# Four graph layers on eight cores: k multiplied ahead of q, next inputs turned at attention's place, one output moved on ScalarE, weight chunks redistributed

## The chip, the cores and the metric

One Trainium2 chip; the kernel runs on 8 of its cores, each with its own eighth of the graphs, with no exchange between them. The metric is device time in microseconds (us) of the slowest core. Engines: PE (TensorE) multiplies and transposes, ACT (ScalarE), DVE (VectorE) and POOL (GpSimd) work on tiles elementwise, SP issues the DMAs. Each runs its own list of instructions in order; semaphores tie the lists together.

## The reference

For each of 128 graphs of 64 tokens with 384 features, with an adjacency matrix per graph:

```
x = layernorm(x + DIGCN(x))      # two layers: softmax(h h'/t) * adj, three weight matrices, layer norm, relu
x = layernorm(x + ATTN1(x))      # 12 heads, q, k, v, bias 2*adj, output matrix Wo
x = layernorm(x + ATTN2(x))      # 12 heads, q, k, v with biases, masked by adj, no output matrix
x = layernorm(x + REL(x))        # two layers: left and right products, masked exponentials, layer norm, relu
```

So six passes over the data (numbers 0 and 1 DIGCN, 2 and 3 attention, 4 and 5 relational). All is in float32; products with weights are made as three products of split operands (high and low part).

## The kernel before

A core holds 16 graphs as 8 pairs (tiles of 128 tokens by 384 features). One pass of one pair is an item; items 0 to 15 are DIGCN, 16 to 31 attention (24 to 31 its second layer), 32 to 47 relational. The order of all work is written out by hand: `over_steps` walks through steps, and each of three stages has a body called once a step with its own local step s; `item(k)` is the item that the stage began k steps ago. Attention begins at step 14 and relational at step 30, so that their local steps overlap the stage before. Below, "attention step 5" is s = 5 of the attention body, that is step 19.

In a full attention step PE transposes the probabilities of item(5) (L652), multiplies v of item(3) (L486), makes the scores of item(4) (L680), transposes the input of item(0) (`transpose_x`, L520), multiplies q in even or k in odd steps for two items at once (27 matmuls, `feature_major`, L486), mixes values with probabilities (`mix`, L697), and in the first attention layer projects with Wo and transposes the heads (L713). From local step 14 on `transpose_x` comes ahead of the scores. ACT in the same step: `keep_probs_t` (two copies, L930), weights' high parts (`take_weights`, L831), `finish` of an item leaving the stage (L854), the turned input's high part (`take_hi`, L814, and for DIGCN and relational items a plain copy, L819), two exponentials (L939), and `keep`, the copy of q (L950, with biases L954) or of k (L962 and L966, twice as much, once for each row parity). DVE adds biases and masks to the scores, takes maxima, makes the low part of the turned input (`take_lo`, L1052), divides the mixed heads (`divide`: L1317, L1332) and makes weights' low parts (L1060). POOL subtracts the maxima (L1593), adds residuals (L1606, L1618) and makes layer norm scales (L1494 to L1500).

What ties them near the change: the scores of an item wait for k, q, and the copies of the item before's transposed probabilities (L930). `take_hi` of a relational item n from 36 on waits for `u_ready` of n - 4, the product L766, since it overwrites that item's buffers. An output of DIGCN, item 15, is finished in the DIGCN body of step 19, ahead of the attention body of that step, and waits there for a scale from POOL. Weights come by SP's one queue into three rotating buffers; matrix m may be loaded when the low part of matrix m - 3 is made. `SPLIT_AT` says in which local step the three chunks of each matrix are split, `LOAD_AT` when each is loaded. SP also issues the spreading of v (L424), which waits for a mix.

## Time and profile before

| | |
|---|---|
| time, median of 3 runs | 386.07 us (385.86 to 387.28) |
| the profiled execution | 387.16 us |
| its span, slowest core (core 0) | 385.4 us (all cores 382.9 to 385.4) |
| mean granted TensorE clock | 0.983 to 0.987 of full speed |
| busy on core 0: PE | 357.6 us, 93% |
| busy: DVE, POOL, ACT | 265.6, 214.4, 210.0 us |
| DMA engines' mean share, queue q1 | 23.7% |

The span runs from a core's first to its last instruction. The profiled execution's own time is 1.8 us above its span, and 1.1 us above the median of the runs. A busy PE means that a matmul was in flight, not that it ran at its peak. The trace gives behind an instruction the idle time of its engine just before it, and the instruction that ended it.

### The profile page before, as it was taken

The numbers are of one execution on the slowest core, as the hardware profiler recorded it, in microseconds if no ns is written. First come the engines' busy times: TensorE is split into PE (matmuls) and PEld (weight loads), VectorE is DVE, ScalarE is ACT, GpSimd is POOL, SyncE is SP. The second block draws the span as 40 slices with busy tenths as digits, with TensorE's granted clock in tenths as the row PEclk, the third lists the DMA queues.
The fourth block names the chain that finished last, engine by engine and source line by source line (L and its number), as shares of the span: only waits on it lengthen the run. The fifth ranks groups of instructions, "written<-read, shape, count | busy, mean of one in ns | idle before, by whom it ended". The sixth has DMA issues, their size and how long they took to land.

```text
span 385.4 us, 9369 instructions; the slowest of 8 cores (382.9 to 385.4 us)
## 1 busy us (share of the span) xinstructions
PE 357.6 (93%) x3206; PEld 318.2 (83%) x3206; DVE 265.6 (69%) x738; ACT 210.0 (54%) x464; POOL 214.4 (56%) x413
## 2 busy tenths in 40 slices
PE   7898999999999889999999998988999999999960
PEld 4787898989899778999999997977899898989840
DVE  2558888889997877877776786554465664557584
ACT  3655585757663754545465755465555545363422
POOL 7045545466766532444455666666374554657775
PEclk9999999999999999999999999999999999999985
DMA  7971405222203113113121311423122000001102
GB/s 185 218 249 18 95 8 126 71 65 51 66 3 71 40 31 88 27 41 93 26 82 26 88 26 40 106 69 86 51 52 52 9 12 11 12 13 48 37 21 82
DMA packets 21119, 24.04 MB, mean 62 GB/s; under 512 B 11344, under 2 KB 18000, under 8 KB 21072
## 3 DMA queue, kind: packets, MB, share of 16 engines
q1 hardware_dynamic: 21072, 23.44, 23.7%
q8 instruction: 26, 0.43, 0.5%
q14 instruction: 21, 0.17, 0.2%
HBM read 18.62 MB, written 1.57 MB: 52 GB/s over the span
## 4 chain that ended last, share of the span: by engine, by line
PE 84%; ACT 3%; POOL 3%; DVE 3%; issue 3%; DMA 2%; SPq 1%; POOLq 0%; ACTq 0%; DVEq 0%
PE bank L486 59%; PE bank L520 4%; PE bank L565 3%; PE bank L766 3%; PE bank L680 3%; PE bank L697 3%; PE bank L569 3%; DMA w_raw<-in_weights 2%; PE bank L652 2%; PE bank L581 1%; ACT hidden_or_k L966 1%; ACT attn_work L930 1%; PE bank L544 1%; PE bank L713 1%; POOL zln L1497 1%
## 5 line engine op out<-in xcount | busy, mean ns | idle before, releaser
L486 PE MATMUL bank<-w_hi,xt_hi 128*128 128x384 f32 x240 | 86.8, 362 | 1.6 <-DVE w_lo L1067 1.4
L486 PE MATMUL bank<-xt_hi,w_hi 128*128 128x256 f32 x288 | 82.9, 288 | 0.0
L486 PE MATMUL bank<-w_hi,xt_lo 128*128 128x384 f32 x240 | 80.7, 336 | 0.0
L486 PE MATMUL bank<-w_lo,xt_hi 128*128 128x384 f32 x240 | 80.5, 336 | 0.0
L486 PE MATMUL bank<-xt_lo,w_hi 128*128 128x256 f32 x288 | 79.8, 277 | 0.0
L486 PE MATMUL bank<-xt_hi,w_lo 128*128 128x256 f32 x288 | 79.7, 277 | 0.0
L1052 DVE TENSOR_TENSOR xt_lo<-bank,xt_hi 128x384 fp32r<-128x384 f32 x48 | 26.6, 554 | 51.2 <-ACT whole_inputs L819 37.6
L486 PEld LDWEIGHTS bank<-xt_hi,w_hi 128*128 128x128 f32 x288 | 54.1, 188 | 3.2 <-issue 3.1
L1540 POOL TENSOR_TENSOR attn_work<-attn_work,vec 128x384 f32<-128x384 f32 x32 | 32.5, 1039 | 43.2 <-ACT attn_work L882 43.2
L486 PEld LDWEIGHTS bank<-xt_lo,w_hi 128*128 128x128 f32 x288 | 54.1, 188 | 0.0
L486 PEld LDWEIGHTS bank<-xt_hi,w_lo 128*128 128x128 f32 x288 | 54.1, 188 | 0.0
L486 PEld LDWEIGHTS bank<-w_hi,xt_hi 128*128 128x128 f32 x240 | 45.2, 188 | 5.4 <-DVE w_lo L1067 2.4
L486 PEld LDWEIGHTS bank<-w_lo,xt_hi 128*128 128x128 f32 x240 | 45.4, 189 | 0.0
L486 PEld LDWEIGHTS bank<-w_hi,xt_lo 128*128 128x128 f32 x240 | 45.1, 188 | 0.0
L1593 POOL TENSOR_TENSOR attn_work<-attn_work,top 128x384 f32<-128x384 f32 x32 | 26.6, 832 | 24.3 <-DVE top L1300 22.5
L882 ACT ACTIVATE attn_work<-bank 64x384 f32<-64x384 f32 x64 | 31.1, 485 | 11.6 <-PE bank L486 9.5
L939 ACT ACTIVATE attn_work<-attn_work 128x384 f32<-128x384 f32 x32 | 16.7, 524 | 33.9 <-POOL attn_work L1593 33.9
L1627 POOL TENSOR_TENSOR graph_work<-graph_work,vec 128x384 f32<-128x384 f32 x16 | 16.0, 1001 | 31.0 <-ACT graph_work L1028 31.0
L1494 POOL TENSOR_SCALAR zln<-zmv 128x1 f32<-128x1 f32 x32 | 8.3, 260 | 42.9 <-DVE zmv L1155 41.8
L854 ACT ACTIVATE normed<-z,zln 128x384 f32<-128x384 f32 x31 | 22.0, 710 | 17.2 <-POOL zln L1500 17.1
L814 ACT ACTIVATE xt_hi<-bank 128x384 fp32r<-128x384 f32 x48 | 23.5, 491 | 13.7 <-PE bank L520 13.2
L1060 DVE TENSOR_TENSOR w_lo<-w_raw,w_hi 128x384 fp32r<-128x384 f32 x48 | 27.4, 597 | 0.0
(138 smaller groups left out, 769.1 us busy)
## 6 DMA issues: line engine op xcount, KB each, us to landing
w_raw<-in_weights SPq DMA_DIRECT2D x18, 576.0 KB, 4.9
v_in<-v_kept_tile SPq DMA_DIRECT2D x64, 49.5 KB, 2.0
vec<-in_vectors SPq DMA_DIRECT2D x6, 288.0 KB, 4.7
normed<-in_x SPq DMA_DIRECT2D x8, 192.0 KB, 9.1
edges<-in_adj SPq DMA_DIRECT2D x48, 32.0 KB, 1.7
out<-normed SPq DMA_DIRECT2D x8, 192.0 KB, 1.9
vec<-in_vectors SPq DMA_DIRECT2D x2, 480.0 KB, 6.7
vec<-in_vectors SPq DMA_DIRECT2D x4, 192.0 KB, 5.9
```

The lines of the kernel that those rows point to most:

```text
L486: last = nc.tensor.matmul(outp, l(c), r(c), start=(c == 0 and k == 0), stop=(c == C - 1 and k == 2))
L520: last = nc.tensor.transpose(turned(n)[:, c * P:(c + 1) * P], source(n)[:, c * P:(c + 1) * P], ident[:, :])
L565: last = nc.tensor.matmul(bank[halves[g], ctx_bank(n), 0:D], delta2[:, b, halves[g]], values[:, b, g * D:(g + 1) * D], start=True, stop=True)
L814: nc.scalar.activation(xt_hi[:, n % 4].rearrange("p c i -> p (c i)"), turned(n), ACT.Copy).then_inc(xt_hi_ready.sem, 1)
L854: nc.scalar.activation(target(n), z_of(n), ACT.Identity, bias=zln[:, n % 2, 2:3], scale=zln[:, n % 2, 1:2]).then_inc(fin_ready.sem, 1)
L882: last = nc.scalar.activation(values[to, n % 2, g * D:(g + 1) * D], bank[halves[g], side_bank(n, m), 0:D], ACT.Copy)
L939: nc.scalar.activation(probs[:, 2 * first:2 * end], shifted[:, 2 * first:2 * end], ACT.Exp, scale=SCALE[n // PAIRS]).then_inc(probs_ready[ ...
L1052: nc.vector.tensor_tensor(xt_lo[:, n % 4].rearrange("p c i -> p (c i)"), turned(n), xt_hi[:, n % 4].rearrange("p c i -> p (c i)").bitcast( ...
L1060: nc.vector.tensor_tensor(w_lo[:, w, c], w_raw[:, m % RAW, c], w_hi[:, w, c].bitcast(fp32), ALU.subtract).then_inc(weights_lo, 1)
L1540: nc.gpsimd.tensor_tensor(both, both, vec[:, n // PAIRS % 2, g], ALU.add).then_inc(sides_kept[g].sem, 1)
L1593: nc.gpsimd.tensor_tensor(shifted[:, slots], scores[:, slots], top[:, n % 2, slots].unsqueeze(2).broadcast_to([P, count, N]), ALU.subtract ...
L1627: nc.gpsimd.tensor_tensor(lin_values[:, n % 2], lin_values[:, n % 2], vec[:, n // PAIRS % 2, 0], ALU.add).then_inc(lin_kept.sem, 1)
```

## The change

Four edits. First, the attention stage multiplies k in even steps and q in odd ones; k now uses the accumulator area that q had, and the other way round. k's copy is cut into its two halves: one at the old place behind the exponentials of the even step, the other in the next step behind `keep_probs_t`. Second, the inputs of relational items 32 to 38 are turned in the attention bodies of the same steps (attention steps 16 to 22), on PE, ACT and DVE. Third, item 15 is finished behind `keep_probs_t` of attention step 5, and in that step `mix` is called ahead of the last 9 of the 27 matmuls of q. Fourth, Wo is loaded and split first of the four matrices of attention's first layer, two steps earlier than any was, and the splitting of the second layer's matrices is spread over attention steps 5 to 9 in place of 4 to 6.

```diff
-    SPLIT_AT = {1: ((4, 4, 5), (5, 6, 6), (6, 7, 7)), 2: ((9, 9, 9), (10, 11, 12), (13, 14, 15), (17, 17, 18)),
-                3: ((4,) * C, (5,) * C, (6,) * C), 4: ((12,) * C, (13,) * C, (14,) * C),
+    SPLIT_AT = {1: ((4, 4, 5), (5, 6, 6), (6, 7, 7)), 2: ((8, 8, 8), (9, 9, 9), (10, 11, 12), (13, 14, 15)),
+                3: ((5, 6, 6), (7, 7, 8), (8, 9, 9)), 4: ((12,) * C, (13,) * C, (14,) * C),
                 5: ((4, 5, 6), (6, 7, 8), (8, 9, 9))}
 
-    LOAD_AT = {1: (0, 2, 4), 2: (0, 1, 2, 3), 3: (0, 2, 5), 4: (0, 2, 4), 5: (0, 2, 4)}
+    FIRST_OF = {2: 3}
+    LOAD_AT = {1: (0, 2, 4), 2: (-2, 0, 1, 2), 3: (0, 2, 5), 4: (0, 2, 4), 5: (0, 2, 4)}
...
+        def next_input(s, item):
+
+            return item(0) if s < RUN else RUN + s
+
+        def own_input(s, item):
+
+            return item(0) if s >= LAG[ATTN] else None
...
+        def qk_batch_at(s, item):
+
+            return 1 - s % 2, item(2 + s % 2)
...
+        def order_of(p):
+
+            first = FIRST_OF.get(p)
+            rest = [k for k in range(MATS[p][1]) if k != first]
+            return rest if first is None else [first, *rest]
...
-                    if item(0) is not None:
-                        transpose_x(item(0))
+                    transpose_x(next_input(s, item))
...
-                    m, n = batch_at(s, item)
+                    m, n = qk_batch_at(s, item)
                     if n is not None:
                         pe.wait_ge(*xt_lo_ready.upto(n + 1))
                         if n % PAIRS == 0:
-                            weights_split(n // PAIRS, m)
-
-                        if m == 1:
-                            pe.wait_ge(*qk_kept[0].upto(n + 1))
-                        elif qk_kept[1].has(n - 1):
-                            pe.wait_ge(*qk_kept[1].upto(n - 1))
+                            weights_split(n // PAIRS, 1)
+
+                        if m == 0:
+                            pe.wait_ge(*qk_kept[1].upto(n + 1))
+                        elif qk_kept[0].has(n - 1):
+                            pe.wait_ge(*qk_kept[0].upto(n - 1))
                         else:
                             pe.wait_ge(*logits_ready.upto(n - 1))
-                        if m == 1 and ctx_summed.has(n - 1):
+                        if m == 0 and ctx_summed.has(n - 1):
                             pe.wait_ge(*ctx_summed.upto(n - 1))
-                        feature_major(TWO_AT[m], n, m).then_inc(qk_ready[m].sem, 2)
+                        if item(5) != RUN:
+                            feature_major(TWO_AT[1 - m], n, m).then_inc(qk_ready[m].sem, 2)
+                        else:
+                            feature_major(TWO_AT[1 - m], n, m, range(C - 1))
                     if item(5) is not None:
                         mix(item(5))
+                    if item(5) == RUN:
+                        feature_major(TWO_AT[1 - m], n, m, (C - 1,)).then_inc(qk_ready[m].sem, 2)
...
-                    if p >= 2:
+                    if p >= 2 and order_of(p)[k] < MATS[p - 2][1]:
...
-                    if item(4) is not None:
+                    if item(4) is not None and item(4) < RUN - 1:
...
+                def keep_k(n, r):
+
+                    buf = n // 2 % 2
+                    act.wait_ge(*qk_ready[1].upto(n + 1))
+                    act.wait_ge(*xt_ready.upto(PAIRS + PAIRS // 2 - 1 if buf == 0 else RUN - 1))
+                    act.wait_ge(k_rows_ready, 1)
+                    of = flat_bank[:, TWO_AT[0]:TWO_AT[0] + 2 * D].rearrange("p (c x n) -> p c x n", c=C, n=N)
+                    if n // PAIRS == 2:
+                        last = nc.scalar.activation(k_in[:, buf, :, :, r], of, ACT.Identity,
+                                                    scale=pair_rows[:, r:r + 1])
+                    else:
+                        for c in range(C):
+                            last = nc.scalar.activation(k_in[:, buf, c, :, r], of[:, c], ACT.Identity,
+                                                        bias=k_bias_rows[:, r, c:c + 1],
+                                                        scale=pair_rows[:, r:r + 1])
+                    last.then_inc(qk_kept[1].sem, 1)
...
+                    if item(5) == RUN:
+                        finish(RUN - 1)
+                    m, n = qk_batch_at(s, item)
+                    if m == 0 and n is not None:
+                        keep_k(n, 1)
                     take_weights(split_at(1, s))
                     if item(7) is not None:
                         finish(item(7))
-                    if item(0) is not None:
-                        take_hi(item(0))
+                    take_hi(next_input(s, item))
                     if item(4) is not None:
                         exponentials_of_heads(item(4))
-                    m, n = batch_at(s, item)
                     if n is not None:
-                        keep(n, m)
+                        if m == 1:
+                            keep_k(n, 0)
+                        else:
+                            keep_q(n)
...
-                    if item(0) is not None:
-                        take_lo(item(0))
+                    take_lo(next_input(s, item))
```

Line numbers after the change are some 25 to 40 higher. How the instructions stand now at the places that the prediction speaks of:

ACT, step 19 and the start of step 20 (attention step 5: `normed<-z,zln` is the finishing of item 15, `attn_work<-bank` the copies of item 16's transposed probabilities, `hidden_or_k` is k, `inputs` the turned heads). Before:

```order
L950 ACTIVATE q_in<-bank 128x768
L854 ACTIVATE normed<-z,zln 128x384
L930 ACTIVATE attn_work<-bank 128x384 x2
L831 ACTIVATE w_hi<-w_raw 128x1152
L814 ACTIVATE xt_hi<-bank 128x384
L939 ACTIVATE attn_work<-attn_work 128x384 x2
L962 ACTIVATE hidden_or_k<-bank,pair_rows 128x12x64 x2
L975 ACTIVATE inputs<-bank 128x384
L930 ACTIVATE attn_work<-bank 128x384 x2
```

The change:

```order
L995 ACTIVATE hidden_or_k<-bank,pair_rows 128x12x64
L960 ACTIVATE attn_work<-bank 128x384 x2
L884 ACTIVATE normed<-z,zln 128x384
L995 ACTIVATE hidden_or_k<-bank,pair_rows 128x12x64
L861 ACTIVATE w_hi<-w_raw 128x1152
L844 ACTIVATE xt_hi<-bank 128x384
L969 ACTIVATE attn_work<-attn_work 128x384 x2
L979 ACTIVATE q_in<-bank 128x768
L1008 ACTIVATE inputs<-bank 128x384
L960 ACTIVATE attn_work<-bank 128x384 x2
```

q's copy has gone behind the exponentials of this step, the copies of the transposed probabilities stand ahead of item 15's finishing, and one half of k follows that.

ACT, attention steps 19 and 20 (steps 33 and 34, the end of the stage; `attn_work<-attn_work` the exponentials of item 31, `m_kept` is the relational stage's left and right product, `graph_work<-bank 128x384` its values, `graph_work<-graph_work` its first exponential). Before:

```order
L930 ACTIVATE attn_work<-bank 128x384 x2
L854 ACTIVATE normed<-z,zln 128x384
L939 ACTIVATE attn_work<-attn_work 128x384 x2
L1016 ACTIVATE m_kept<-bank 128x768
L814 ACTIVATE xt_hi<-bank 128x384
L819 ACTIVATE whole_inputs<-bank 128x384
L1028 ACTIVATE graph_work<-bank 128x384
L930 ACTIVATE attn_work<-bank 128x384 x2
L854 ACTIVATE normed<-z,zln 128x384
L871 ACTIVATE graph_work<-graph_work 128x64
```

The change:

```order
L960 ACTIVATE attn_work<-bank 128x384 x2
L884 ACTIVATE normed<-z,zln 128x384
L844 ACTIVATE xt_hi<-bank 128x384
L849 ACTIVATE whole_inputs<-bank 128x384
L969 ACTIVATE attn_work<-attn_work 128x384 x2
L1055 ACTIVATE m_kept<-bank 128x768
L1067 ACTIVATE graph_work<-bank 128x384
L960 ACTIVATE attn_work<-bank 128x384 x2
L884 ACTIVATE normed<-z,zln 128x384
L844 ACTIVATE xt_hi<-bank 128x384
L849 ACTIVATE whole_inputs<-bank 128x384
L901 ACTIVATE graph_work<-graph_work 128x64
```

The pair `xt_hi`, `whole_inputs` of item 35 has gone from behind `m_kept` to ahead of the exponentials; that of item 36, which stood further down, now stands ahead of the first relational exponential.

DVE, step 34 (attention step 20, then the relational body: `heads` of item 31, `graph_work` the masked logits of item 32). Before:

```order
L1317 RECIPROCAL hinv<-bank 128x12
L1332 TENSOR_TENSOR heads<-bank,hinv 128x384
L1380 TENSOR_TENSOR graph_work<-bank,graph_work 128x128
L1386 TENSOR_TENSOR graph_work<-graph_work 128x64
L1082 TENSOR_TENSOR graph_work<-graph_work,edges 128x64
L1083 ISA graph_work,dsum<-graph_work,edges 128x64
L1083 ISA dsum 128x1
L1098 TENSOR_SCALAR denom<-dsum 128x1
L1052 TENSOR_TENSOR xt_lo<-bank,xt_hi 128x384
```

The change:

```order
L1091 TENSOR_TENSOR xt_lo<-bank,xt_hi 128x384
L1356 RECIPROCAL hinv<-bank 128x12
L1371 TENSOR_TENSOR heads<-bank,hinv 128x384
L1418 TENSOR_TENSOR graph_work<-bank,graph_work 128x128
L1424 TENSOR_TENSOR graph_work<-graph_work 128x64
L1121 TENSOR_TENSOR graph_work<-graph_work,edges 128x64
L1122 ISA graph_work,dsum<-graph_work,edges 128x64
L1122 ISA dsum 128x1
L1137 TENSOR_SCALAR denom<-dsum 128x1
```

The low part of the turned input of item 36 has gone from behind the mask (its old row is `xt_lo` near the end) to ahead of the reciprocal.

## Rows read from the trace of the kernel before

**Rows 1.** Busy time by stretch: us, each engine busy (xinstructions), granted clock, DMA share, GB/s
```profile
35.00:118.00 83.00, 82.78 (x603) 73.95 (x602) 71.89 (x241) 54.54 (x132) 49.05 (x83) 1.00 0.26 60
118.00:160.00 42.00, 38.20 (x410) 34.60 (x408) 33.21 (x69) 22.52 (x39) 18.95 (x32) 1.00 0.18 50
160.00:226.00 66.00, 65.91 (x716) 61.28 (x712) 47.74 (x105) 37.56 (x73) 32.56 (x59) 1.00 0.21 56
226.00:273.00 47.00, 41.40 (x530) 38.10 (x530) 26.20 (x57) 27.22 (x59) 30.32 (x58) 1.00 0.25 66
```

**Rows 2.** Timeline, PE, 126 to 153: start, us, engine, line, tiles [idle before]
```profile
126.88 0.89 PE L680 MATMUL bank<-hidden_or_k,q_in 64*64 64x128 f32 x24 [0.32 <-ACT hidden_or_k L962]
...
135.24 0.89 PE L680 MATMUL bank<-hidden_or_k,q_in 64*64 64x128 f32 x24 [1.54 <-ACT attn_work L930]
...
141.77 0.55 PE L713 MATMUL bank<-ident,heads 128*128 128x128 f32 x3 [1.25 <-DVE heads L1332]
...
152.23 0.55 PE L713 MATMUL bank<-ident,heads 128*128 128x128 f32 x3 [0.70 <-DVE heads L1332]
```

**Rows 3.** Timeline, ACT, 125 to 149
```profile
125.04 1.70 ACT L962 ACTIVATE hidden_or_k<-bank,pair_rows 128x768 f32<-128x768 f32 x2 [2.59 <-PE bank L486]
...
131.44 0.79 ACT L950 ACTIVATE q_in<-bank 128x768 f32<-128x768 f32 x1
133.63 0.71 ACT L854 ACTIVATE normed<-z,zln 128x384 f32<-128x384 f32 x1 [1.40 <-POOL zln L1500]
134.24 0.85 ACT L930 ACTIVATE attn_work<-bank 128x384 f32<-128x384 f32 x2
...
148.04 1.17 ACT L831 ACTIVATE w_hi<-w_raw 128x1152 fp32r<-128x1152 f32 x1 [4.42 <-issue]
```

**Rows 4.** The chain that ended last, one batch of q or k
```profile
165.84 3.08 PE bank L486 x27
```

**Rows 5.** Timeline, POOL, 139.75
```profile
139.75 1.01 POOL L1606 TENSOR_TENSOR y<-normed,vec 128x384 f32<-128x384 f32 x1
```

**Rows 6.** Timeline, DVE, 139 and 151
```profile
139.76 1.03 DVE L1311 TENSOR_SCALAR nonzero<-biggest 128x12 f32<-128x12 f32 x1
...
151.07 0.17 DVE L1311 TENSOR_SCALAR nonzero<-biggest 128x12 f32<-128x12 f32 x1
```

**Rows 7.** Timeline, PE, 238 to 272
```profile
238.70 0.89 PE L680 MATMUL bank<-hidden_or_k,q_in 64*64 64x128 f32 x24 [1.47 <-ACT attn_work L930]
...
255.69 0.89 PE L680 MATMUL bank<-hidden_or_k,q_in 64*64 64x128 f32 x24 [1.64 <-ACT attn_work L930]
...
260.65 0.49 PE L520 MATMUL bank<-ident,normed 128*128 128x128 f32 x3
...
263.40 0.89 PE L680 MATMUL bank<-hidden_or_k,q_in 64*64 64x128 f32 x24 [1.60 <-ACT attn_work L930]
...
271.86 0.93 PE L697 MATMUL bank<-v_in,attn_work 128*64 128x66 f32 x24 [0.89 <-ACT attn_work L930]
```

**Rows 8.** Timeline, ACT, 234 to 263
```profile
234.97 2.83 ACT L966 ACTIVATE hidden_or_k<-bank,k_bias_rows,pair_rows 128x256 f32<-128x256 f32 x6
...
261.62 0.48 ACT L814 ACTIVATE xt_hi<-bank 128x384 fp32r<-128x384 f32 x1
...
262.36 0.89 ACT L930 ACTIVATE attn_work<-bank 128x384 f32<-128x384 f32 x2
```

**Rows 9.** Timeline, PE, 272 to 277
```profile
272.59 0.85 PE L766 MATMUL bank<-m_kept,whole_inputs 128*64 128x128 f32 x12
...
276.55 0.27 PE L544 MATMUL bank<-ident,graph_work 128*128 128x128 f32 x1
```

**Rows 10.** Timeline, DVE, 272 to 279
```profile
272.82 0.23 DVE L1317 RECIPROCAL hinv<-bank 128x12 f32<-128x12 f32 x1 [1.39 <-PE bank L697]
...
275.57 0.07 DVE L1083 DVE_READ_ACCUMULATOR2_ANT dsum<- 128x1 f32 x1
...
278.88 0.56 DVE L1052 TENSOR_TENSOR xt_lo<-bank,xt_hi 128x384 fp32r<-128x384 f32 x1 [3.04 <-ACT whole_inputs L819]
```

More of the change, by code:

```diff
@@ L385, in load_matrix @@
                     sp.wait_ge(weights_lo, C * (m - RAW + 1))
-                sp.dma_start(w_raw[:, m % RAW], weights[m]).then_inc(weights_in[m % RAW], 16)
+                p, k = matrix_of(m)
+                sp.dma_start(w_raw[:, m % RAW], weights[MATS[p][0] + k]).then_inc(weights_in[m % RAW], 16)
             def load_vectors(p):
@@ L400, in prefetch @@
                     return
-                if t in LOAD_AT[p + 1]:
-                    load_matrix(MATS[p + 1][0] + LOAD_AT[p + 1].index(t))
+                for q, at in ((p + 1, t), (p + 2, t - PAIRS)):
+                    if at in LOAD_AT.get(q, ()):
+                        load_matrix(MATS[q][0] + LOAD_AT[q].index(at))
                 if t == (5 if p in GRAPH else 7):
@@ L496, in token_major, with feature_major @@
                              lambda c: w_hi[:, w, c], lambda c: w_lo[:, w, c], C * m if n == 0 else None)
-            def feature_major(at, n, m):
+            def feature_major(at, n, m, chunks=range(C)):
                 w, xs = 4 * (n // PAIRS % 2) + m, n % 4
-                for k in range(C):
+                for k in chunks:
                     cols = slice(k * P, (k + 1) * P)
@@ L786, in body @@
                         else:
-                            pe.wait_ge(*qk_kept[1].upto(first - 1))
+                            pe.wait_ge(*qk_kept[0].upto(first - 1))
                         feature_major(TWO_AT[m], first, m).then_inc(m_ready[m].sem, 2)
@@ L792, in body @@
                         transpose_delta(n)
-                    if item(0) is not None:
+                    if own_input(s, item) is not None:
                         transpose_x(item(0))
@@ L837, in take_chunks @@
                     act.wait_ge(weights_in[m % RAW], 16 * (m // RAW + 1 - (m % RAW == 0)))
-                    if p >= 2:
+                    if p >= 2 and order_of(p)[k] < MATS[p - 2][1]:
                         act.wait_ge(*weights_read(p - 2))
-                    nc.scalar.activation(w_hi[:, p % 2 * 4 + k, c], w_raw[:, m % RAW, c], ACT.Copy
+                    nc.scalar.activation(w_hi[:, p % 2 * 4 + order_of(p)[k], c], w_raw[:, m % RAW, c], ACT.Copy
                                          ).then_inc(weights_hi, 1)
@@ L940, in exponentials_of_heads, with keep_q @@
                                              ACT.Exp, scale=SCALE[n // PAIRS]).then_inc(probs_ready[k].sem, 1)
[L942 to L944 removed]
+                def keep_q(n):
+                    act.wait_ge(*qk_ready[0].upto(n + 1))
                     act.wait_ge(small_in, 32)
[L946 to L969 removed]
@@ new lines, in keep_q @@
+                    of = flat_bank[:, TWO_AT[1]:TWO_AT[1] + 2 * D]
+                    to = q_in[:, n // 2 % 2].rearrange("p c j i -> p (c j i)")
+                    if n // PAIRS == 2:
+                        last = nc.scalar.activation(to, of, ACT.Copy)
+                    else:
+                        for c in range(C):
+                            part = slice(c * 2 * P, (c + 1) * 2 * P)
+                            last = nc.scalar.activation(to[:, part], of[:, part], ACT.Identity,
+                                                        bias=bias_col[:, 0, c:c + 1])
@@ new lines, in keep_q @@
+                    last.then_inc(qk_kept[0].sem, 2)
+                def keep_k(n, r):
[4 more added lines that the diff above has]
+                    of = flat_bank[:, TWO_AT[0]:TWO_AT[0] + 2 * D].rearrange("p (c x n) -> p c x n", c=C, n=N)
+                    if n // PAIRS == 2:
+                        last = nc.scalar.activation(k_in[:, buf, :, :, r], of, ACT.Identity,
+                                                    scale=pair_rows[:, r:r + 1])
+                    else:
+                        for c in range(C):
+                            last = nc.scalar.activation(k_in[:, buf, c, :, r], of[:, c], ACT.Identity,
+                                                        bias=k_bias_rows[:, r, c:c + 1],
+                                                        scale=pair_rows[:, r:r + 1])
+                    last.then_inc(qk_kept[1].sem, 1)
@@ L1020, in body @@
                         take_delta_t(n)
-                    if item(0) is not None:
+                    if own_input(s, item) is not None:
                         take_hi(item(0))
@@ L1346, in body @@
                         keep_scores(item(4))
-                    if item(0) is not None:
-                        take_lo(item(0))
+                    take_lo(next_input(s, item))
                     if item(4) is not None and item(4) // PAIRS == 2:
@@ L1417, in body @@
                         z_aggregate(ended)
-                    if item(0) is not None:
+                    if own_input(s, item) is not None:
                         take_lo(item(0))
```

34 lines of the change are left out of this document (6 added, 28 removed).

## Prediction, made before the changed kernel ran

> **What bounds the kernel now.** I read the page's busy shares first, then the busy times by stretch, then PE's own waits in the timeline. PE works 357.6 of 385.4 us, so the time can fall only where PE stands still, or if its work shrinks, and the change leaves every matmul as it is. The stretches say where PE stands still [rows 1]. Between 35 and 118 us (DIGCN) it misses 0.22 us, between 160 and 226 (full attention steps) 0.09. Two stretches are left: 118 to 160, the beginning of attention, with 42.00 - 38.20 = 3.80 us, and 226 to 273, its end, with 47.00 - 41.40 = 5.60 us. The granted clock is 1.00 in all of them, the 2.4 GHz level, so no term of the clock enters. The lead-in and the last 20 us are not touched.
>
> Each stretch consists of four waits, which the timeline names. At the beginning [rows 2]: 0.32 for k's copy, 1.54 for the transposed probabilities of item 16, 1.25 and 0.70 for the divided heads of items 16 and 17; together 3.81. At the end [rows 7]: 1.47, 1.64 and 1.60 ahead of the scores of items 28, 30, 31, and 0.89 ahead of the last mix; together 5.60. So 9.4 us are the most that the change can win: 376.7 us.
>
> **The change, part by part.**
>
> Step 18, 0.32 us. k's copy of 1.70 us starts at 125.04, behind PE's last matmul of the batch, and ends when PE already waits [rows 3, 2]. Now q comes last, and its copy takes 0.79 [rows 3]: 125.83, ahead of 126.56, when PE arrives. Gain 0.32. The first half of k lies a step earlier.
>
> Step 19, scores of item 17, 1.54 us. ACT stands 1.40 us in item 15's finishing, which waits for POOL's scale, and only then copies the probabilities [rows 3]. PE is ready at 135.24 - 1.54 = 133.70. With the copies first, they start when the half of k is done (it stands where q's 0.79 us ended at 132.23; half of 1.70 is 0.85, so 132.3) and take 0.85: 133.15. Gain 1.54. What is late next: finishing then runs from 133.6 to 134.35 and the second half of k to 135.2, while PE wants to begin q at 133.70 + 0.89 + 0.49 = 135.1 at the latest, 134.8 at the earliest [rows 2, 7]. Up to 0.4 us of new wait, but it does not count, because of the next term.
>
> Step 19, heads of item 16, 1.25 us. Moving `mix` ahead of 9 of the 27 matmuls gives PE 3.08 / 3 = 1.03 us to do [rows 4] while DVE divides. But DVE is not free then. Its comparison `nonzero` took 1.03 us at 139.76 and 0.17 in the next step [rows 6], and POOL had begun a two-input add of 1.01 us at 139.75 [rows 5]; the comparison ended with it. Both chains start from the scores (135.24): POOL's add 4.51 us behind, DVE's comparison 4.52. Neither is moved against the scores by the change. If the 0.86 us recur, the heads are ready 141.77 - 135.24 = 6.53 us behind the scores' start as before, and this wait keeps its length whatever PE does in between: gain 0. If not, the gain is 0.86. I take 0, because the order of the two has one cause in both kernels; and the new wait of the last paragraph lies inside these 6.53 us. The Trainium skill (SBUF — State Buffer, section Who interferes with whom) says that a DVE instruction in a two-port mode and a GpSimd instruction use one pair of ports, that the one that starts first keeps it for its whole length, and that the other blocks. By that rule the sum is the one with 0; without it, reading 1.03 as an accident, it would be 0.86 us shorter. The trace agrees with it at this place.
>
> Step 20, heads of item 17, 0.70 us. ACT waited 4.42 us until 148.04 for a matrix of the second attention layer, and everything behind it, the turned input and with it DVE's division, came late [rows 3, 2]. That matrix is now split two steps later and the one before it much earlier. Gain 0.70.
>
> Beginning: 0.32 + 1.54 + 0 + 0.70 = 2.56.
>
> Attention steps 16 and 18, 1.47 and 1.64 us. Both waits are for the copies of probabilities that stand behind k's six copies, 2.83 us from 234.97 on [rows 8, 7]. Now half of it stands there at most: q has as many elements as half of k, so 2.83 / 2 = 1.42. The copies start 1.41 us sooner. At 238.70 the remaining 0.06 is covered by the turning of item 32, which now precedes the scores (PE 0.49 busy, some 0.4 of its own [rows 7]); at 255.69 the two copies of the turned input, 262.36 - 261.62 = 0.74 us of ACT [rows 8], are also gone from between. Gain 1.47 + 1.64 = 3.11.
>
> Attention step 19, 1.60 us. The chain is: last matmul of the batch, `m_kept`, the two copies of the turned input, the copies of probabilities, scores. Only the two copies go: 0.74 gained, 0.86 remain. Attention step 20, 0.89 us: the chain runs from the relational values over their copy to the probabilities and is not shortened, but the turning of item 36 falls into the wait: 0.4 gained.
>
> What is moved comes back in step 34. ACT's `take_hi` of item 36 waits for `u_ready` of item 32, that is for L766, which PE does only behind the mix: 272.59 + 0.85 = 273.44 [rows 9]. Before, `take_hi` stood behind the relational exponential, DVE's low part even behind the mask. Now DVE's order is low part, reciprocal, heads, logits, mask. So: 273.44, plus 0.74 for ACT's first copy and the start of its second (0.9 to its end), plus 0.56 for the low part [rows 10], gives 274.9. The reciprocal stood at 272.82 and the mask ended 275.64, 2.82 us later [rows 10]; now 277.75. PE wants to transpose it at 276.55 [rows 9]. New wait 1.2 us, where 0.9 us of slack were. Bounds: 0.3, if those 2.82 us hold one blocked instruction as in [rows 5, 6], which then runs free (0.86 less), and 1.5, if the waits between the engines come on top as 0.1 each. I take 1.2, as the rows give it. Items 37 and 38 wait in the same way but land before DVE gets to them.
>
> End: 3.11 + 0.74 + 0.4 - 1.2 = 3.05.
>
> Work at no cost. Wo's splitting goes to step 8: three copies on ACT and, in step 9, three subtractions of 0.56 on DVE. PE misses 0.22 us in the whole of DIGCN, with DVE 71.89 of 83 us busy [rows 1]. So 13% of DVE's time is free, 0.9 us in a step (13 of them in 83 us, 6.4 each), and 1.7 us are gone in two steps; if that cover fails, it costs 1.7 - 0.9 = 0.8 us once. The second half of k in odd steps stands behind the probabilities, where ACT has 66 - 37.56 us free in 66 [rows 1]. SP's load of Wo moves past two loads of edges, which are waited for by nobody for a step.
>
> Sum: 2.56 + 3.05 = 5.6 us. The profiled execution would go from 387.16 to 381.5; it lies 1.1 above the median of the runs, whose 386.07 becomes **380.5**. For this kernel about 0.5%, 1.9 us, can be told from no change.
>
> **Rivals.**
>
> 1. The port is missed or the new wait is small: POOL's add and the comparison no longer meet (0.86 more), the logits come in time (0.9 more). For it: the meeting hangs on 0.01 us. Against: it is the same in both chains. 377.9 to 379.6.
>
> 2. Only part of the waits goes, because another releaser stands close behind: POOL's subtraction and the exponentials start only with the scores, and at 238.70 q's copy leaves no margin but the turning. If each of the two waits at 238.70 and 255.69 keeps half, and 0.8 us appear in DIGCN, the gain is 5.6 - 1.6 - 0.8 = 3.2: 382.9. Taken as 381.2 to 384.1.
>
> 3. The change does not do what it says: the freed time is given back step by step until the end, as PE's list is in order and the relational stage begins with DVE late. Gain under 1.9: 384.2 to 388.
>
> 4. Slower. In each of seven odd attention steps (5 to 17) PE cannot begin q until ACT has copied k's second half, which was not so before. The half is 0.85 us, with biases 1.42, and between the scores' start and q lie 0.89 + 0.49 us. It decides when the copy ends over 1.1 us behind q's place in all seven: 7 x 1.07 = 7.5, less 5.6, gives 388.0 and more. Against it: in full steps the probabilities are copied long before the scores [rows 1].
>
> **How the numbers follow.** Forecast (379.6 to 381.2) 0.50, rival 1 0.20, rival 2 0.18, rival 3 0.07, rival 4 0.05. The range 378.0 to 383.4 takes in the bounds of the two disputed terms, and most of rival 2. Faster by over 0.5%: 0.88, within it 0.07, slower 0.05.
>
> **What the new profile would show.** Right: PE misses about 1.2 us around item 16's heads and nothing at the three other places of the beginning; the comparison beside POOL's add lasts about 1 us again; no wait ahead of the scores of items 28 and 30, under 1 us ahead of item 31's; a new wait of about 1.2 us for the mask at the relational transposition in step 34, with ACT's `xt_hi` waiting for L766. Wrong: a wait for k ahead of q in odd steps, a wait in DIGCN, or DVE's division ahead of where I put it.

## The result, and the profile after

The changed kernel takes 380.95 us (median of 4 runs, 380.75 to 383.56), the kernel before 386.23 in the same comparison: ratio 0.987, 95% interval 0.985 to 0.989. The profiled execution took 380.75 us with spans of 378.1 to 379.0 by core.

The time is that of the slowest core, and one or two cores of the eight are often 1 to 3 us behind (where I followed such a core, from its first weight matrices on, below). So I compare kernels by a second number too: the median of a run's eight spans, averaged over its runs. It is 378.6 us for the changed kernel (378.55 to 378.8 in four runs) and lay between 383.3 and 384.1 in every run of the kernel before. The gain by it is 5.0 us. In five of the experiments below, as in some executions of the kernel before, one run fell in a slower state, with a granted clock of 0.81 to 0.95 on the cores of one die; times and spans are of the other runs.

The stretches of [rows 1] in the kernel after, core 1, which is its slowest (us, busy time of PE, its weight loads, DVE, ACT and POOL, granted clock, DMA share, GB/s):

```profile
35.00:118.00 83.00, 82.67 (x604) 73.86 (x603) 72.93 (x238) 55.09 (x132) 50.28 (x85) 1.00 0.27 62
118.00:160.00 42.00, 40.98 (x426) 37.49 (x425) 31.90 (x67) 22.65 (x40) 17.50 (x31) 1.00 0.19 52
160.00:226.00 66.00, 65.91 (x729) 61.08 (x727) 50.27 (x109) 39.38 (x77) 36.63 (x64) 1.00 0.21 54
226.00:273.00 47.00, 44.54 (x536) 40.91 (x534) 26.67 (x63) 27.12 (x60) 29.19 (x56) 1.00 0.29 68
```

PE now misses 1.02 us at the beginning of attention, where it missed 3.80, and 2.46 at its end, where it missed 5.60. DIGCN, with Wo's splitting added, misses 0.33 (0.22 before). Where the rest stands, PE's timeline of the same core says (start, busy, tiles, and in brackets the idle time ahead with its releaser):

```profile
132.49 0.89 PE L706 MATMUL bank<-hidden_or_k,q_in 64*64 64x128 f32 x24
...
139.03 0.55 PE L739 MATMUL bank<-ident,heads 128*128 128x128 f32 x3 [1.02 <-DVE heads L1371]
...
256.17 0.89 PE L706 MATMUL bank<-hidden_or_k,q_in 64*64 64x128 f32 x24 [0.83 <-ACT attn_work L960]
...
264.30 0.92 PE L723 MATMUL bank<-v_in,attn_work 128*64 128x66 f32 x24 [0.56 <-ACT attn_work L960]
...
270.21 0.33 PE L570 MATMUL bank<-ident,graph_work 128*128 128x128 f32 x1 [1.06 <-DVE dsum L1122]
```

The four brackets are all the waits that are left from 118 us on to the tail: 3.47 us against 9.41 in [rows 2, 7]. The first row has no bracket: the wait of 1.54 ahead of the scores of item 17 is gone. Behind it the comparison `nonzero` lies beside POOL's add again, as in [rows 5, 6]:

```profile
136.04 0.94 DVE L1345 TENSOR_REDUCE biggest<-attn_work 128x12 f32<-128x768 f32 x1
137.02 1.03 DVE L1350 TENSOR_SCALAR nonzero<-biggest 128x12 f32<-128x12 f32 x1
137.96 0.22 DVE L1356 RECIPROCAL hinv<-bank 128x12 f32<-128x12 f32 x1
```
```profile
137.01 1.01 POOL L1644 TENSOR_TENSOR y<-normed,vec 128x384 f32<-128x384 f32 x1
```

The wait for the mask in step 34 is new. DVE's timeline there shows the order that the prediction described: low part, reciprocal, heads, logits, mask.

```profile
266.88 0.56 DVE L1091 TENSOR_TENSOR xt_lo<-bank,xt_hi 128x384 fp32r<-128x384 f32 x1 [4.37 <-ACT whole_inputs L849]
267.35 0.22 DVE L1356 RECIPROCAL hinv<-bank 128x12 f32<-128x12 f32 x1
...
268.40 0.94 DVE L1424 TENSOR_TENSOR graph_work<-graph_work 128x64 f32<-128x64 f32 x1
269.66 0.35 DVE L1121 TENSOR_TENSOR graph_work<-graph_work,edges 128x64 f32<-128x64 f32 x1 [0.32 <-ACT graph_work L901]
```

DVE stands 4.37 us for ACT's copy, though the mix that its reciprocal needs had ended at 265.2. Behind it the logits take 0.94 us, beside an add of POOL:

```profile
268.25 1.01 POOL L1656 TENSOR_TENSOR z<-heads,normed 128x384 f32<-128x384 f32 x1 [2.58 <-DVE heads L1371]
```

### The profile page after: what moved, and what is told of

Same layout as the page of the kernel before. It is cut to its first block, busy times and chain, and to the rows that moved or that the text cites. A ratio compares the mean times of both kernels' runs of the same rounds, so it can differ in the third digit from the quotient of the medians.

```text
span 379.0 us, 9366 instructions; the slowest of 8 cores (378.1 to 379.0 us)
## 1 busy us (share of the span) xinstructions
PE 358.0 (94%) x3206; PEld 318.9 (84%) x3206; DVE 266.3 (70%) x738; ACT 210.2 (55%) x464; POOL 214.6 (57%) x413
## 4 chain that ended last, share of the span: by engine, by line
PE 88%; DVE 3%; POOL 2%; DMA 2%; issue 2%; ACT 1%; SPq 1%; POOLq 0%; DVEq 0%; ACTq 0%
PE bank L512 62%; PE bank L546 4%; PE bank L706 3%; PE bank L591 3%; PE bank L723 3%; PE bank L796 3%; PE bank L595 3%; PE bank L678 3%; DMA w_raw<-in_weights 2%; PE bank L607 1%; PE bank L570 1%; PE bank L739 1%; POOL zln L1535 1%; POOL ln L1570 0%; ACT attn_work L960 0%
```

## The experiments

Twelve kernels, each against the kernel before on the same chip. They ran in four groups, in which the spans of the kernel before average 383.6 to 383.8, so spans of different groups compare within about 0.2 us. Each kernel undoes or adds one or two things in the changed kernel; "span" is the averaged median of the eight spans, 378.6 for the changed kernel itself.

| kernel | time, us | ratio to before, 95% | span, us |
|---|---|---|---|
| 1 mix behind | 381.83 | 0.985 to 0.990 | 378.55 |
| 2 add later | 379.92 | 0.981 to 0.986 | 377.75 |
| 3 both | 381.50 | 0.985 to 0.989 | 378.6 |
| 4 finishing back | 383.01 | 0.988 to 0.994 | 379.5 |
| 5 weights back | 381.89 | 0.986 to 0.990 | 379.3 |
| 6 weights and finishing back | 383.66 | 0.990 to 0.994 | 380.95 |
| 7 turning back | 381.70 | 0.985 to 0.990 | 378.9 |
| 8 k and q back | 383.83 | 0.991 to 0.995 | 380.65 |
| 9 late on ACT and DVE | 381.10 | 0.982 to 0.988 | 378.7 |
| 10 late on all three | 380.06 | 0.979 to 0.985 | 377.45 |
| 11 late on ACT and DVE, add later | 380.42 | 0.981 to 0.986 | 378.0 |
| 12 late on all three, add later | 379.68 | 0.980 to 0.985 | 376.7 |

**1 to 3: what binds item 16's heads.** The edits (1 the first, 2 the second, 3 both):

```
-  mid-batch: mix(item(5)) between q's chunks 0, 1 and chunk 2   (item 16)
+  feature_major(...) whole, then mix(item(5))

+  if heads_ready.has(n - 1):
+      pool.wait_ge(*heads_ready.upto(n - 1))
   nc.gpsimd.tensor_tensor(y[:, n % 2], residual_of(n), vec[:, 0, 1], ALU.add)
```

> The changed kernel with one edit undone: in attention step 5 `mix` of item 16 stands behind all 27 matmuls of q again, not ahead of the last 9. Theory: the heads of item 16 are bound by DVE's comparison, which lies beside POOL's add until 138.05 us, and the mix, which would then end at about 137.8, is still in time for the reciprocal. PE's wait ahead of the heads' transposition stays 1.0 us, heads 6.5 us behind the scores, and the time stays 380.9 within 0.2. Rival: the move of `mix` is what gave its share of the gain, so the mix comes 1.03 us later, the wait grows from 1.02 to 2.05 us and the time to 382.0.

> The changed kernel with POOL's add of the residual and Wo's bias (y, 1.01 us) held back until the heads of the item before are divided, so that it no longer lies beside DVE's comparison. Theory: the comparison takes 0.17 us in place of 1.03, the reciprocal starts at about 137.2 us, the heads are ready 0.86 us sooner and PE's wait of 1.02 us ahead of their transposition shrinks to about 0.16; the time goes down by 0.86 to 380.1. Rival: the 1.03 us are the comparison's own wait for something else, or the heads are bound by the mix; then nothing changes, 380.9, and the wait stays 1.0.

> Both edits at once: POOL's add held back as in the run before, and `mix` of item 16 behind all 27 matmuls. Theory: without the comparison's wait it is the mix that binds. It ends at about 137.8 us, reciprocal, product and heads take another 1.1, and PE's wait is 0.9 us: 0.1 us less than in the changed kernel, so 380.8, while the two edits apart give 380.9 and 380.1. So the move of `mix` is worth 0.7 us only where the add is out of the way. Rival (each edit has a worth of its own, whatever the other): the sum of the two, 1.03 - 0.86, wait 1.2 us, 381.1.

From the scores' start to the heads' transposition it took, on the same core 1 in each: 6.54 us in the changed kernel (6.53 in the one before), 6.55 with the mix behind, 5.69 with the add later, 6.42 with both. Kernel 2, PE, and of kernel 3 the same row:

```profile
131.88 0.89 PE L706 MATMUL bank<-hidden_or_k,q_in 64*64 64x128 f32 x24
...
137.57 0.55 PE L739 MATMUL bank<-ident,heads 128*128 128x128 f32 x3 [0.16 <-DVE heads L1371]
```
```profile
138.77 0.55 PE L739 MATMUL bank<-ident,heads 128*128 128x128 f32 x3 [1.14 <-DVE heads L1366]
```

So the theory holds (0.1 us less than in the changed kernel was expected of kernel 3, 6.42 came), and the two edits are not additive: the earlier mix is worth nothing beside the locked comparison and 0.73 us without it; the later add is worth 0.85 with the earlier mix, 0.13 without. In kernel 2 the comparison took 0.17 us again (core 3):

```profile
137.26 0.17 DVE L1350 TENSOR_SCALAR nonzero<-biggest 128x12 f32<-128x12 f32 x1
```

The idle times missed: with the mix behind, PE's wait is 1.25 us, not 1.0, for the same 6.55, and with both edits it is 1.14, not 0.9, nearer to the rival's 1.2. PE's own way from the scores to the heads is 5.30 us with the mix behind and 5.52 with it inside the batch. Of these 0.22, I estimate from the starts of the matmuls (5.22 and 5.37 us until the next could start) that 0.15 is the broken batch; the rest lies in how the last matmul's end is counted. It is hidden in the wait.

The time of kernel 1 (381.83, against 380.95) is the rival's 382.0, but nothing else of the rival is there: the wait is 1.25 where it wanted 2.05, and the span is the changed kernel's. This shows why I read spans: in the profiled execution six of its cores lie at 378.4 to 378.7, one at 379.4, and core 2, at 380.4, fell behind from 9 us on, in front of everything that was edited. PE on core 1 and on core 2 of that kernel:

```profile
8.84 0.44 PE L512 MATMUL bank<-w_hi,xt_hi 128*128 128x384 f32 x1 [0.47 <-DVE w_lo L1101]
```
```profile
9.73 0.45 PE L512 MATMUL bank<-w_hi,xt_hi 128*128 128x384 f32 x1 [1.28 <-DVE w_lo L1101]
```

The wait is half of what core 2 loses. At 11.81 us it is 0.90 behind core 1, at 33.12 it is 1.90 behind, with no further wait of its own between; but from 13 to 15 us its granted clock is 0.50, the 1.2 GHz level, and core 1's is 1.00. Before the clock fell, PE had stood 1.28 us and then 0.85 for a copy of ACT. The slowest core of kernel 4's profiled execution (core 4, 381.7 us) shows the same: a wait of 1.92 us until 10.29, 0.85 more until 12.37, and a clock of 0.50 from 13 to 15.

**4 to 6: who made the 1.54 us ahead of the scores of item 17.** The edits (4 the first, 5 the second, 6 both):

```
-  if item(4) is not None and item(4) < RUN - 1: finish(item(4))     # DIGCN
+  if item(4) is not None: finish(item(4))
-  if item(5) == RUN: finish(RUN - 1)                                # attention

   SPLIT_AT, FIRST_OF and LOAD_AT of matrices 2 and 3 as in the kernel before
```

> The changed kernel with item 15's finishing on ACT at its old place, at the end of DIGCN's last step and ahead of the copies of item 16's probabilities. Theory: ACT stands still again until POOL's scale is there (about 131.8 us), so the copies start at 132.5 in place of 131.1, and PE waits about 1.5 us ahead of the scores of item 17: 382.4. The second half of k then also comes later, but behind the same wait. Rival: k's and q's new order has already made room on ACT at this place (q's copy is 0.79 us where k's was 1.70), and PE waits 0.6 us or less: 381.5 or below.

> The changed kernel with the weight matrices loaded and split at their old steps. Theory: at the scores of item 17 nothing returns, because item 15's finishing no longer stands ahead of the copies of the probabilities; the matrix of the second attention layer is late on some cores only, where 0.7 us of wait ahead of item 17's heads come back. Spans 378.6 to 379.3 by core, time 380.9 to 381.7. Rival: the four subtractions of DVE and the two copies of ACT that are back in steps 18 and 19 delay the probabilities by themselves, and 0.5 us or more of wait stand ahead of the scores of item 17 on every core: 381.5 or more on all of them.

> Both edits undone together: item 15's finishing ahead of the copies of the probabilities, and the weights split at their old steps. With the finishing alone the wait ahead of the scores of item 17 was 0.73 us, not the 1.54 of the kernel before, and POOL's three small operations for item 15's scale took 0.22, 0.57 and 0.26 us, where in the kernel before, beside four subtractions of DVE, they took 0.59, 0.73 and 0.53. Theory: these subtractions slow POOL by 0.8 us, and with both edits undone the three operations take 1.85 us again and the wait is 1.5 us, though the weights alone bring none. Spans 380.1 (380.8 where the matrix is late), time 382.5. Rival: the 0.8 us came from k's and q's old order; then the wait stays 0.7 us and POOL's operations are short: 381.7.

With the finishing back alone PE waited 0.73 us on all cores, half of what I expected and just above the rival's bound. With both back it waited 1.54, and with the weights alone back nothing stood at this place. So each of the two edits shortens this wait by itself: the later finishing by all of it, whatever the weights, and the weights by 0.8 of it. POOL's three operations for item 15's scale, with the finishing back (core 1) and with both back (core 2), and beside the latter DVE:

```profile
130.23 0.22 POOL L1530 TENSOR_SCALAR zln<-zmv 128x1 f32<-128x1 f32 x1
130.53 0.57 POOL L1533 TENSOR_TENSOR zln<-zln,minus_half 128x1 f32<-128x1 f32 x1
131.21 0.26 POOL L1536 TENSOR_SCALAR zln<-zmv,zln 128x1 f32<-128x1 f32 x1
```
```profile
130.44 0.59 POOL L1530 TENSOR_SCALAR zln<-zmv 128x1 f32<-128x1 f32 x1
131.11 0.73 POOL L1533 TENSOR_TENSOR zln<-zln,minus_half 128x1 f32<-128x1 f32 x1
131.96 0.53 POOL L1536 TENSOR_SCALAR zln<-zmv,zln 128x1 f32<-128x1 f32 x1
```
```profile
130.40 1.96 DVE L1097 TENSOR_TENSOR w_lo<-w_raw,w_hi 128x384 fp32r<-128x384 f32 x4
```

Beside four subtractions in a row the three take 0.37, 0.16 and 0.27 us more, 0.80 together, and the subtractions keep their 0.49 us each. 0.73 + 0.80 = 1.53 is the wait. The Trainium skill (SBUF — State Buffer, section Who interferes with whom) says that a DVE instruction with both inputs in SBUF contends with a GpSimd instruction that reads SBUF; these subtractions are of that kind, and the rows agree.

With the weights back (kernel 5) two other waits stand on all cores, of the sort that my fourth rival described: PE cannot begin q until the second half of k is copied. Ahead of the first ACT has weights to copy (0.93 us at 118.83); ahead of the second it has item 15's finishing, which waits for POOL's slowed scale (core 1, PE and ACT):

```profile
120.80 0.36 PE L512 MATMUL bank<-xt_hi,w_hi 128*128 128x256 f32 x1 [0.52 <-ACT hidden_or_k L995]
134.00 0.36 PE L512 MATMUL bank<-xt_hi,w_hi 128*128 128x256 f32 x1 [0.27 <-ACT hidden_or_k L995]
138.91 0.55 PE L739 MATMUL bank<-ident,heads 128*128 128x128 f32 x3 [0.46 <-DVE heads L1371]
```
```profile
132.36 0.71 ACT L884 ACTIVATE normed<-z,zln 128x384 f32<-128x384 f32 x1 [0.54 <-POOL zln L1538]
132.97 0.88 ACT L995 ACTIVATE hidden_or_k<-bank,pair_rows 128x768 f32<-128x768 f32 x1
```

The second is swallowed by the heads' wait, which shrinks to 0.46: from the scores of item 17 to their transposition it takes 6.55 us as before. The first counts, and by more than its idle time: from the turning ahead of it to the scores of item 16 PE takes 5.82 us (core 1), in the changed kernel 5.07. The turning and the batch's first matmul in the changed kernel, and the turning in kernel 5:

```profile
120.67 0.49 PE L546 MATMUL bank<-ident,normed 128*128 128x128 f32 x3
120.92 0.37 PE L512 MATMUL bank<-xt_hi,w_hi 128*128 128x256 f32 x1
```
```profile
119.79 0.49 PE L546 MATMUL bank<-ident,normed 128*128 128x128 f32 x3
```

Without a wait the batch begins 0.25 us behind the turning's start, 0.24 before the turning's end; idle time counts only from that end. 0.52 + 0.24 = 0.76. These 0.75 us are the whole of the 0.7 that the spans grew. Kernel 6 fits as well: 378.6 + 0.75 + 1.54 = 380.9, measured 380.95; I had expected 380.1, without the wait at 121 us. For the same wait kernel 5's time, 381.89, lies above my range and in the rival's, whose mechanism did not come. The late matrix itself showed as idle time on two of kernel 5's eight cores: 0.49 us ahead of item 17's heads on core 3, 0.17 on core 6.

**7 and 8: the turning, and k and q.** The edits:

```
7  next_input: return item(0);  own_input: return item(0)
8  qk_batch_at: return s % 2, item(2 + s % 2);  q in TWO_AT[0], k in TWO_AT[1],
   both keep_k(n, 0) and keep_k(n, 1) at the end of odd steps
```

> The changed kernel with the turning of items 32 to 38 back at the relational stage's place, on PE, ACT and DVE. Theory: it gave back most of what it won. At the end of attention the waits become 0.06 and 0.23 us ahead of the scores of items 28 and 30 (what q's shorter copy leaves of 1.47 and 1.64), and 1.60 and 0.89 as before; together 2.8 us. In the changed kernel they are 0.83, 0.56 and the new wait for the mask of 1.06, together 2.45. So the spans grow by only 0.3 us and the time is 381.3. Rival: the new wait of 1.06 us does not come from the turning but from DVE's work in step 34, and stays; then the end costs 3.8 us, the time is 382.3.

> The changed kernel with q multiplied in even steps and k in odd ones again, both copies of k behind one another. Theory: k's copy of 1.70 us costs 0.32 us ahead of the scores of item 16, nothing at item 17's, and at the end 1.47 - 0.4 = 1.1 ahead of the scores of item 28 and 1.64 - 0.74 = 0.9 ahead of item 30's, in place of nothing. Sum 2.3 us: the spans go from 378.6 to 380.9, the time to 383.2. Rival: with the input turned early most of k's copy is covered, and the order of k and q is worth the 0.32 us and little else: 381.3 to 381.9.

The turning is worth 0.3 us by the spans, the number that I expected, but in part by luck. Its 1.06 us for the mask vanish with it. Items 28 and 30 wait for nothing, and item 29's step has 0.74 us that were in no list, again k's second half ahead of q (kernel 7, core 2):

```profile
241.07 0.89 PE L706 MATMUL bank<-hidden_or_k,q_in 64*64 64x128 f32 x24 [0.26 <-ACT attn_work L961]
242.44 0.36 PE L512 MATMUL bank<-xt_hi,w_hi 128*128 128x256 f32 x1 [0.48 <-ACT hidden_or_k L1000]
...
256.84 0.89 PE L706 MATMUL bank<-hidden_or_k,q_in 64*64 64x128 f32 x24 [1.60 <-ACT attn_work L961]
...
265.30 0.92 PE L723 MATMUL bank<-v_in,attn_work 128*64 128x66 f32 x24 [0.89 <-ACT attn_work L961]
```

Together 3.23 us of wait, where I had listed 2.8 and the changed kernel has 2.45. The spans grow by less than these 0.78, since the changed kernel loses 0.4 us behind attention beyond its listed waits (below, under 9 to 12).

So the new order of k and q needs the early turning: it takes ACT's two copies of the turned input (0.74 us) from between the halves of k.

Undoing k and q costs 2.0 us of span. The waits are (core 2) 0.31 ahead of the scores of item 16, 1.13 of item 28 and 0.46 of item 30. The last I expected at 0.9; PE's turning covers 0.4 us there too, which I had counted for item 28 alone.

```profile
234.97 0.89 PE L706 MATMUL bank<-hidden_or_k,q_in 64*64 64x128 f32 x24 [1.13 <-ACT attn_work L960]
...
250.90 0.89 PE L706 MATMUL bank<-hidden_or_k,q_in 64*64 64x128 f32 x24 [0.46 <-ACT attn_work L960]
```

**9 to 12: the new wait, and what is left to win.** The edits, with LATE = 36 (9 takes late on ACT and DVE; 10 turns late on PE as well; 11 and 12 add kernel 2's wait of POOL to 9 and 10):

```
   attention:   if next_input(s, item) < LATE: take_hi / take_lo / transpose_x
   relational:  if item(0) is not None and item(0) >= LATE: the same
```

> The changed kernel, but the two copies of ACT and the subtraction of DVE that take items 36, 37 and 38 from the turning bank stand at the relational stage's place again; PE's turning of them stays ahead of the mix. Theory: the new wait of 1.06 us for the mask in step 34 comes from DVE's in-order queue, where the low part of item 36, late by the relational product of item 32, holds up reciprocal, heads and logits. With the low part behind the mask, DVE divides right behind the mix (about 265.1 us) and the mask is there by 267.5, PE wants it at 269.15: the wait is gone, those of 0.83 and 0.56 stay. Spans 377.6 in place of 378.6, time 380.0. Rival: the low part is then late itself, for the relational values of item 36 two steps on, or the wait is for the exponential behind ACT's other work; then 0.5 us or more come back and the spans stay at 378.1 or above.

> As the run before, but PE turns items 36 to 38 at the relational stage's place too. Theory: PE's turning of item 36 is what filled 0.3 to 0.4 us of the wait ahead of attention's last mix, so that wait grows from 0.56 to 0.9 us, as it was in the kernel before, and the mask's wait is gone too: spans 378.0, time 380.3. Rival: what shortened that wait was ACT's copies of the turned input, gone from ahead of the probabilities; then it stays 0.56, and the spans are 377.6.

> Both repairs of the changed kernel together: POOL's add held back until the heads of the item before are divided (0.85 us by the run of that edit alone), and the taking of items 36 to 38 at the relational stage's place (1.0 us by theory). They lie 130 us apart on the path and share no instruction, so they should add: spans 376.7 in place of 378.6, time 379.1, faster than both kernels. Rival: one of them uses slack that the other needs, and the sum is under 1.3 us: spans 377.3 or above.

> Both repairs of the changed kernel together: POOL's add held back until the heads of the item before are divided, and items 36 to 38 turned and taken at the relational stage's place on PE, ACT and DVE alike. Theory: the two lie 130 us apart and share no instruction, so their gains in the spans add: 378.6 - 0.9 - 1.2 = 376.5, time 379.2, faster than both kernels and than either repair. PE's waits from 118 us on are 0.16 us ahead of item 16's heads, 0.83 ahead of the scores of item 31 and 0.89 ahead of the last mix, 1.9 together, against 3.5 in the changed kernel. Rival: the gains overlap, and the spans stay at 377.0 or above.

In kernel 9 the mask's wait is gone, so its cause is shown. But PE's turning of items 37 and 38 then waits until DVE has emptied the turning bank, and nothing is won. My expectation had not asked who needs that bank next (core 2). The span, 378.7, lies in the rival's range, though neither of its two reasons is what happened. Kernel 11 has the same two waits, so it gains only 0.7 us over kernel 9, the later add's share, and misses its 376.7 by 1.3:

```profile
271.60 0.52 PE L548 MATMUL bank<-ident,normed 128*128 128x128 f32 x3 [0.56 <-DVE xt_lo L1094]
...
279.18 0.52 PE L548 MATMUL bank<-ident,normed 128*128 128x128 f32 x3 [0.55 <-DVE xt_lo L1094]
```

With PE's turning late as well (kernel 10) both are gone and the last mix waits 0.89 in place of 0.56, so the turning did fill 0.33 us of it. By the idle times 0.73 us are won, by the spans 1.2. The rest does not show as idle time. One step from relational product to relational product, step 35, in the changed kernel (core 1) and in kernel 10 (core 2), with the mask's transposition between:

```profile
273.01 0.88 PE L796 MATMUL bank<-m_kept,whole_inputs 128*64 128x128 f32 x12
...
277.15 0.33 PE L570 MATMUL bank<-ident,graph_work 128*128 128x128 f32 x1
...
279.95 0.88 PE L796 MATMUL bank<-m_kept,whole_inputs 128*64 128x128 f32 x12
```
```profile
271.42 0.88 PE L799 MATMUL bank<-m_kept,whole_inputs 128*64 128x128 f32 x12
...
275.41 0.27 PE L572 MATMUL bank<-ident,graph_work 128*128 128x128 f32 x1
...
278.14 0.88 PE L799 MATMUL bank<-m_kept,whole_inputs 128*64 128x128 f32 x12
```

The step takes 6.94 us against 6.72. Of the 0.22, 0.15 lie ahead of the mask's transposition, which starts 4.14 us behind the product against 3.99. The mask's last operation on DVE ended at 277.10, 0.05 us before that start (core 1):

```profile
277.02 0.08 DVE L1122 DVE_READ_ACCUMULATOR2_ANT dsum<- 128x1 f32 x1
```

The same 0.05 lies between the two in step 34, on all eight cores. So the mask is late in step 35 too, by 0.15 us, and no bracket says so because the matmul ahead is still in flight. In step 34 the same counting makes the wait 1.22 us in place of 1.06 (5.19 from product to transposition against 3.97 in kernel 10, core 2). What is left, 0.07 in step 35 and 0.06 in step 34, stands with the turning, by itself between other matmuls here and right behind the mask's transposition in kernel 10. 1.22 + 0.15 + 0.13 - 0.33 = 1.17 is the 1.2 of the spans.

Kernel 12 joins both repairs: 376.7 us of span, 1.9 below the changed kernel (expected 376.5), and 379.68 us, 1.3 below it in time. It is the fastest of all that were run, by the spans clearly; by the time its interval overlaps those of kernels 2, 9, 10 and 11. Its waits (core 2):

```profile
137.90 0.55 PE L741 MATMUL bank<-ident,heads 128*128 128x128 f32 x3 [0.17 <-DVE heads L1375]
...
255.03 0.89 PE L708 MATMUL bank<-hidden_or_k,q_in 64*64 64x128 f32 x24 [0.83 <-ACT attn_work L963]
...
263.15 0.92 PE L725 MATMUL bank<-v_in,attn_work 128*64 128x66 f32 x24 [0.89 <-ACT attn_work L963]
```

## Why the prediction was right, and where it missed

The forecast was 380.5, the time 380.95: 5.3 us won in the comparison, 5.0 by the spans, where 5.6 were summed. Term by term (idle times; where it matters, PE's way from start to start of the same matmuls):

- Step 18, 0.32: gone, and back at 0.31 when k and q are undone.
- Step 19, 1.54: gone. The later finishing is enough for that, as forecast: with the weights at their old place nothing returns here. But the wait had two causes, 0.73 of ACT's order and 0.8 of POOL slowed by DVE's subtractions. The prediction read the 1.40 us of ACT's standing in [rows 3] as given and did not ask why POOL's scale was late. For the same reason the new wait of up to 0.4 us for k's second half did not come: it comes (0.27) when the weights are put back, and then lies inside the heads' wait, as the prediction had said.
- Step 19, heads, 0: right, with its reason. 6.54 us behind the scores; the run with the add moved shows the lock as the cause.
- Step 20, 0.70: gone, but over-valued. On the other seven cores of the kernel before this wait was 0.25, 0.51, 0.34, 0.53 and three times nothing, since it hangs on a transfer. The mean over the eight is 0.29 of idle time; from item 16's heads to item 17's PE took 10.46 us on core 0, 10.04 in the mean, and takes 9.60 now. So the term was worth 0.44 in the mean: a mis-sized term, by 0.26 us of span.
- Items 28 and 30, 3.11: both gone. They are not q's copy alone: in kernel 8, with the turning kept, 1.6 of them return; the turning's share was the 0.4 of PE at each place and the 0.74 of ACT.
- Item 31, 0.86 left: 0.83. Last mix, 0.49 left: 0.56.
- Step 34, a new wait of 1.2: 1.06 of idle time, 1.22 by PE's way, released by the mask as forecast. Some 0.7 of it is the logits' 0.94 us beside POOL's add (0.23 in the next step), an estimate that no run tests; the 2.82 us of [rows 10] had held one such blocked instruction too, as the lower bound supposed, but it did not run free.
- Items 37 and 38 "land before DVE gets to them": DVE does not wait for them, but the low part of item 37 stands ahead of the mask too, and the mask is 0.15 us late in step 35. With 0.06 and 0.07 at the two turnings that now stand by themselves, the gain at the end of attention was put 0.3 us too high.
- Work at no cost: PE misses 0.1 us more in DIGCN. The broken batch (about 0.15 us) was not listed; it is hidden in the heads' wait.

With 0.26 of step 20, 0.3 of steps 34 and 35 and 0.1 of DIGCN, 5.6 becomes the 5.0 of the spans. That the time came as near as 0.45 us to the forecast is in part luck: the comparison's gain happens to lie 0.3 us above that of the spans.

The rivals: the first (port missed) fell with the comparison's 1.03 us and the mask's wait. Of the second, which left half of the waits of items 28 and 30, nothing is seen at those places. The third, all given back, fell with the spans. The fourth was not seen in the changed kernel, yet its mechanism appears in kernels 5 and 7, where one of the other edits is missing. In both, the wait is for k's second half behind other work of ACT, in two steps of kernel 5 and one of kernel 7, not seven. What stays open is what makes the first weight matrices late on one core and not on another.

## What to carry to other kernels

When a wait ends in a queue, follow it one engine further before you credit the reordering: half of the 1.54 us was made by a neighbour on DVE. The reordering alone takes away all of it, the weight table alone half, so what each is worth depends on the other. When work is moved ahead of an in-order queue, ask for each engine both what it now waits for and who needs the buffer next; undoing it on two engines of three only moved the wait. Compare the starts of the same matmuls in two kernels, and not idle times alone. Weigh edits in pairs: the earlier mix was worth 0 or 0.73 us, depending on an add on another engine.

## What the runs showed of the hardware

- Three POOL operations on one column, 1.05 us together, took 1.85 beside four back-to-back subtractions of DVE, which were not slowed; a comparison of 12 columns on DVE took 1.03 us in place of 0.17 beside an add of POOL that began 0.01 us before it.
- A wait costs PE more than its idle time, because consecutive matmuls overlap: 0.75 us for 0.52 behind a turning, 1.22 for 1.06 behind a batch, and 0.15 for none shown. A small group of another shape inside a batch cost some 0.15 us, an estimate from the starts of the matmuls (5.37 against 5.22).
- Executions of one kernel differ by the core that is late in its first 16 us: 1.28 against 0.47 us for one weight matrix, and on the late core a granted clock of 0.50 against 1.00 from 13 to 15 us, which costs another 1.0. So a change of less than 1 us shows in the median of the spans before it shows in the time.
